# Two loops of a two-layer attention kernel written out: rows of layer 0, frames and chunks of layer 1

## The chip, the cores and the metric

The kernel runs on one core of a Trainium2 chip. The metric is the device time of one execution in microseconds (us); lower is better. The core has five engines with instruction streams of their own: TensorE (PE, matrix products; its weight loads are listed as PEld), VectorE (DVE), ScalarE (ACT), GpSimd (POOL) and SyncE (SP), which here issues nearly all DMAs. The engines wait for each other through semaphores.

## The reference, cut to what matters

The input is `x`, 8 frames of 128 channels on a 96 x 96 grid, and a picture `rgb` with the same channels. Layer 0 lets each position attend to its neighbours in all frames, layer 1 lets each position of a frame attend to the whole frame, pooled by two:

```
# layer 0: theta, phi, g are 1x1 convolutions of x to 64 channels
keys   = theta(x) at the 17 offsets of two 3x3 windows (dilation 1 and 3), all 8 frames
y      = softmax(phi(x) . keys) @ g(x) at the same places
y_rgb  = the same places of rgb, weighted by relu(a(x) + b(rgb)), a rank-one score
x1     = x + W(y) + W_rgb(y_rgb)
# layer 1, frame by frame, 9216 queries and 2304 pooled keys
q      = theta(x1);  k, v = maxpool2(phi(x1)), maxpool2(g(x1))
out    = x1 + batchnorm(W(softmax(q k) v))
```

All is in float32; products are made of parts in shorter types with a correction term for what the short type leaves out (`probs_low`, `k_lo`, `w_out_lo`).

## The kernel before

A first part (`rgb_fields`, to about 80 us) prepares the picture. It is not touched, and neither are its loops.

**Layer 0** works on one image row after another, 96 in all, and in a row on six tiles of 16 columns (TILES). Per tile TensorE makes scores (L466), VectorE adds a mask and takes the maximum (L761, with L764), ScalarE the exponential (L680), GpSimd the low part of it (L845), TensorE turns both (L555, L562) and, three tiles behind, multiplies them by the values (L477, L482); VectorE divides and adds up (L775, L778, L782). Besides, each row brings the convolutions for a row four ahead: at its first tile TensorE runs the g convolution (`conv_g`, L423) on the tile `x_lead`, as soon as its load has landed; VectorE adds the bias (`g_sum`, L738), GpSimd and ScalarE split it in three parts, the last of them VectorE's L747, a few tiles later. SP's queue then has for each row, in this order: the store of the parts to HBM (`layer_g`, L330), a wait for that store, the read back with overlapping windows (`g_far`, L334, 720 KB), the load of a later row for the queries (`x_row`, L317, 384 KB), the load of the next `x_lead` (L313, 384 KB), which must wait for the convolutions that read its buffer, the store of a finished row (`layer_out`, L383), and five small windows of the picture (L323). All of these go through one DMA queue.

`rows_loop` (L298) gives each engine the same `step` for a row. Rows 0 and 1 and the last four are written out; the 90 between are a hardware loop (`Fori`) of ten passes with nine rows in each (RING, the depth of the ring of rows in SBUF). In the loop the row number is in a register: the count that a wait wants and the address of a DMA are computed from it by the engine before it is used. `step(r, rb, it, r_st)` gets the row (a register expression in the loop), a row number with constant remainder for choosing buffers, the pass, and the row as a constant or None.

**Layer 1** takes eight frames, each in 18 chunks of 512 queries (QC) against 18 tiles of 128 keys. TensorE makes a score twice, once in the form that the maximum is taken from, for the chunk to come (`mx_ps`, L1148, reduced by VectorE, L1439), and once turned, for the exponential (`st_ps`, L1174 and L1176; ScalarE, L1339; the low part on GpSimd or VectorE, L1028), and multiplies by the values (`o_ps`, L1191). The inner chunks also make keys and values of the next frame. At a chunk's end the output is turned (L1199) and convolved (L1204, L1205); at a frame's end this is done for the last chunk at once (`chunk.end`), since no other chunk of the frame follows behind which it could be put.

`chunk_loop` (L1031) gives the order for each engine: a hardware loop over frames; in it three chunks written out, a hardware loop of four passes with three chunks each (UNROLL), three chunks written out, and `chunk.end`. Two functions ask by `isinstance(i, int)` whether the chunk is one of the written-out ones.

```
L1033            with eng.Fori(0, frames) as b:
L1036                with eng.Fori(1, GROUPS - 1) as it:
```

Of the kernel before, what the change touches and what calls it, by code (L numbers as in the profile page):

```python
# [17 lines left out]
HEIGHT = WIDTH = 96  # L18
# [8 lines left out]
RING = 9  # L27
STRIP_COLS = 4
STRIP_KEYS = (STRIP_COLS + 6) * FRAMES
QC = 512  # L30
UNROLL = 3
# [134 lines left out]
def layer0(nc, x_dram, gr_dram, g_dram, x1_dram, identity_dram, mask_dram, rgb_mask_dram,  # L166
# [19 lines left out]
    FIRST, LAST = 2, 4  # L186
    LIFT = 12 * math.log(2.0)

    with ExitStack() as ctx:
# [96 lines left out]
        stored = [sem(f"stored0{u}") for u in range(R3)]  # L286
# [10 lines left out]

        def rows_loop(eng, step):  # L298

            for r in range(FIRST):  # L300
                step(r, r, 0, r)
            with eng.Fori(0, (HEIGHT - FIRST - LAST) // RING) as it:
                for j in range(RING):
                    step(it * RING + (FIRST + j), FIRST + j, it, None)
            for r in range(HEIGHT - LAST, HEIGHT):
                step(r, r, 0, r)

        block = ctx.enter_context(nc.Block())
# [561 lines left out]
def layer1(nc, frames, x_dram, out_dram, g_w, g_b, theta_w, theta_b, phi_w, phi_b, W_w, W_b,  # L870
# [12 lines left out]
    CHUNKS = POS // QC  # L883
    GROUPS = CHUNKS // UNROLL
# [9 lines left out]
    KV_SLOTS = (14, 16)  # L894
# [15 lines left out]
    with ExitStack() as ctx:  # L910
# [6 lines left out]
        x_sb = sb("x_sb", [P, 2, POS])  # L917
# [89 lines left out]
        def parts_of(kt):  # L1007

            return range(min(kt, PART_SLOTS) * PARTS // PART_SLOTS, min(kt + 1, PART_SLOTS) * PARTS // PART_SLOTS)

        def uses_before(b, i, u):


            if isinstance(i, int):
                at = START_USES + i * PARTS + (NCONV if i >= UNROLL else 0)
                return b * FRAME_USES + at, at
            at = START_USES + UNROLL * (PARTS - USES) + u * USES
            return b * FRAME_USES + chunk_group[0] * (UNROLL * USES) + at, at

        chunk_group = [None]  # L1020
# [10 lines left out]
        def chunk_loop(eng, chunk):  # L1031


            chunk.start()
            with eng.Fori(0, frames) as b:
                for u in range(UNROLL):  # L1036
                    chunk(b, b * CHUNKS + u, u, u, u == 0, False)
                with eng.Fori(1, GROUPS - 1) as it:
                    chunk_group[0] = it
                    for u in range(UNROLL):  # L1040
                        chunk(b, b * CHUNKS + it * UNROLL + u, it * UNROLL + u, u, False, False)
                for u in range(UNROLL):
                    i = CHUNKS - UNROLL + u
                    chunk(b, b * CHUNKS + i, i, u, False, i)
                chunk.end(b)

        block = ctx.enter_context(nc.Block())
# [45 lines left out]
        @block.gpsimd  # L1093
        def _(pool):
            pool.sem_inc(res_ready, CREDIT)
            for u in range(UNROLL):
                pool.sem_inc(stored[u], 16)

            def residual(b, g, i, u):
                pool.wait_ge(z_ready, g + 2)  # L1100
                pool.wait_ge(stored[u], (b * GROUPS + i // UNROLL + 1) * 16 if isinstance(i, int)
                             else (b * GROUPS + i[0] + 1) * 16)
                pool.tensor_tensor(res[:, u, :], z_sb[:, u, :],
                                   x_sb[:, bass.ds(b % 2, 1), bass.ds(i * QC if isinstance(i, int)
                                                                      else i[0] * (UNROLL * QC) + i[1] * QC, QC)]
                                   .rearrange("p a n -> p (a n)"), ALU.add).then_inc(res_ready, 1)

            def chunk(b, g, i, u, first, last):
                before = (u + UNROLL - 1) % UNROLL
                for kt in range(KT):  # L1110
                    if by_pool(kt):
                        low_parts(pool, kt, g, low_pool)
                    if kt == 10 and not first:
                        residual(b, g - 1, chunk.before(i, u), before)

            def end(b):
                residual(b, (b + 1) * CHUNKS - 1, CHUNKS - 1, UNROLL - 1)

            def before(i, u):

                if isinstance(i, int):
                    return i - 1
                return (chunk_group[0] - 1, UNROLL - 1) if u == 0 else (chunk_group[0], u - 1)

            chunk.start, chunk.end, chunk.before = lambda: None, end, before
            chunk_loop(pool, chunk)

        @block.tensor
        def _(pe):
# [77 lines left out]
            def chunk(b, g, i, u, first, last):  # L1207
# [4 lines left out]
                for kt in range(KT):  # L1212
# [14 lines left out]
                    for part in parts_of(kt):  # L1227
                        max_scores((u + 1) % UNROLL, part, uses + used, at + used,
                                   k_next if i_st == CHUNKS - 1 else k_hi)
                        used += 1  # L1230
                    if not isinstance(i, int) and kt in KV_SLOTS:
                        if u == 0:
                            pe.wait_ge(x_loaded, (b + 2) * (16 * XLOADS))
                        n = u * len(KV_SLOTS) + KV_SLOTS.index(kt)
                        per_group = UNROLL * len(KV_SLOTS)
                        conv_kv((b + 1) % 2, (chunk_group[0] - 1) * (per_group * CONV) + n * CONV,
                                uses + used, at + used)
                        used += 1
# [164 lines left out]
        def _(dve):  # L1403
# [103 lines left out]
            def chunk(b, g, i, u, first, last):  # L1507
                i_st = None if isinstance(last, bool) else i
                uses, at = uses_before(b, i, u)
                used = 0  # L1510
                for kt in range(KT + 1):
                    if kt == LAG - 0 and not first:
                        divide(g - 1)
                    if kt > 0 and not by_pool(kt - 1):
                        low_parts(dve, kt - 1, g, low_dve)
                    if kt < KT:
                        for part in parts_of(kt):
                            reduce_max(part, uses + used, at + used)
                            used += 1
                    if kt == 8 and not first:  # L1520
                        low_y(g - 1)
                    if kt == 12:
                        low_q((u + 2) % UNROLL, g + 2)
                    if kt == 13:
                        finish_max(uses + PARTS)
                    if kt == 16:
                        low_max((u + 1) % UNROLL, g + 1)
                    if not isinstance(i, int) and kt in KV_SLOTS:
                        n = u * len(KV_SLOTS) + KV_SLOTS.index(kt)
                        per_group = UNROLL * len(KV_SLOTS)  # L1530
                        pool_kv((chunk_group[0] - 1) * (per_group * CONV // 4) + n * (CONV // 4), uses + used, at + used)
                        used += 1
                    if i_st == CHUNKS - 3 and kt == 14:
                        bias_v(uses + PARTS)
                    if i_st == CHUNKS - 3 and kt == 17:
                        bound_v(0, b + 2)
                    if i_st == CHUNKS - 2 and kt == 14:
                        bound_v(1, b + 2)
                    if i_st == CHUNKS - 2 and kt == 17:
                        factor_v(b + 2)  # L1540
# [95 lines left out]
```

## Time and profile before

| what | value |
|---|---|
| time, median of 3 runs | 5948.47 us (5945.62 to 5964.03) |
| the profiled execution, its own time | 5972.37 us |
| its span in the trace | 5969.9 us |
| mean granted clock of TensorE | 0.966 |
| TensorE busy | 5486.2 us, 92% |
| VectorE busy | 4750.5 us, 80% |
| ScalarE, GpSimd busy | 3498.8 us (59%), 2930.9 us (49%) |
| packets of the instruction queue (q8) | 552, 9.04 MB |

The profile is one execution. Layer 0's rows run from about 130 to 2418 us of it, layer 1 from about 2456 us to the end. A time in the trace is counted from the start of the span. An engine's wait is listed with what ended it; "issue" means that nothing which the profile shows ended it. Register and branch instructions, and those that issue a DMA, do not count as busy. The granted clock is a share of TensorE's full speed, whose two levels are 1.2 and 2.4 GHz.

### The profile page before, as it was taken

The page shows a single profiled execution, that of the slowest core. Times are in us where ns is not written, and L with a number is a line of the kernel's source. Part 1 is how long each engine was busy: PE and PEld are TensorE (multiplying, and loading weights), DVE is VectorE, ACT ScalarE, POOL GpSimd, SP SyncE. Part 2 cuts the span into 40 slices and gives each one's busy share as a digit, 9 for nine tenths or more (in the row PEclk, how much of TensorE's full clock was granted, in tenths as well). Part 3 has the DMA queues.
Part 4 walks back from the last instruction along what each step waited for, and adds up shares of the span by engine and source line. Part 5 has one row for each costly group of instructions (what it writes and reads, how often), then busy time and mean ns, then how long its engine had stood idle before and what let it go on. Part 6 is the DMA issues. An engine that isn't in the chain of part 4 may idle for free.

```text
span 5969.9 us, 216283 instructions
## 1 busy us (share of the span) xinstructions
PE 5486.2 (92%) x76678; PEld 3907.5 (65%) x77246; DVE 4750.5 (80%) x9870; ACT 3498.8 (59%) x6706; POOL 2930.9 (49%) x3129
## 2 busy tenths in 40 slices
PE   5989888989988989799999999999999999999999
PEld 3666666666666666466666666666666666666666
DVE  2667666666666666698899889899899889899888
ACT  1666566656666666355655655656656556556556
POOL 1334333334333334255555555555555556556555
PEclk8999999999999999799999999999999999999999
DMA  5544455444544444200100100100100100100000
GB/s 127 104 100 105 96 104 108 99 99 101 106 105 100 101 103 88 74 14 11 44 12 11 44 13 11 44 11 13 44 11 11 44 13 11 44 11 13 13 11 13
DMA packets 608096, 326.25 MB, mean 55 GB/s; under 512 B 571707, under 2 KB 573161, under 8 KB 602985
## 3 DMA queue, kind: packets, MB, share of 16 engines
q1 hardware_dynamic: 607273, 314.98, 22.4%
q8 instruction: 552, 9.04, 0.7%
q14 instruction: 271, 2.22, 0.1%
HBM read 206.63 MB, written 108.28 MB: 53 GB/s over the span
## 4 chain that ended last, share of the span: by engine, by line
PE 33%; DVE 17%; issue 8%; ACT 1%; DVEq 1%; DMA 0%; SPq 0%; ACTq 0%; POOL 0%; POOLq 0%
DVE part_max L1439 11%; PE o_ps L1191 9%; PE st_ps L1176 7%; PE mx_ps L1148 5%; PE st_ps L1174 4%; PE mx_ps L1155 2%; PE m_ps L1139 2%; DVE probs_low L1028 2%; DVE y_hl L1471 2%; PE m_ps L1204 1%; PE m_ps L1170 1%; DVE o_sb L1461 1%; DVE o_sb L1456 1%; PE m_ps L1205 1%; DVEq L1438 0%
## 5 line engine op out<-in xcount | busy, mean ns | idle before, releaser
L1028 POOL TENSOR_TENSOR probs_low<-probs 128x512 f16<-128x512 f32 x1728 | 1833.7, 1067 | 1469.1 <-ACT probs L1339 1447.9
L1339 ACT ACTIVATE probs<-st_ps 128x512 f32<-128x512 f32 x2592 | 1522.3, 594 | 890.7 <-PE st_ps L1176 881.0
L1439 DVE TENSOR_REDUCE part_max<-mx_ps 128x1 f32<-128x512 f32 (+1 forms) x2900 | 1674.8, 626 | 73.8 <-PE mx_ps L1148 68.9
L1176 PE MATMUL st_ps<-q_hl,k_hi 128*128 128x512 f32 x2592 | 1515.8, 585 | 22.5 <-issue 20.8
L1191 PE MATMUL o_ps<-v_t,probs 128*128 128x129 f16 x10368 | 1328.5, 223 | 8.6 <-DVE o_sb L1461 2.9
L1191 PEld LDWEIGHTS o_ps<-v_t,probs 128*128 128x128 bf16 x10368 | 930.5, 98 | 530.1 <-issue 370.0
L1191 PE MATMUL o_ps<-v_t,probs_low 128*128 128x65 f16 x10368 | 1027.7, 193 | 0.0
L845 POOL TENSOR_TENSOR probs_low<-probs 128x400 f16<-128x400 f32 x576 | 491.6, 854 | 1003.7 <-ACT probs L680 1003.7
L1148 PE MATMUL mx_ps<-k_hi,q_hl 128*128 128x512 f32 (+1 forms) x2720 | 888.8, 384 | 27.4 <-DVE part_max L1439 26.3
L1191 PEld LDWEIGHTS o_ps<-v_t,probs_low 128*128 128x128 f16 x10368 | 861.2, 99 | 43.1 <-issue 43.1
L1028 DVE TENSOR_TENSOR probs_low<-probs 128x512 f16<-128x512 f32 x864 | 801.3, 927 | 86.3 <-ACT probs L1339 81.8
L680 ACT ACTIVATE probs<-neg_s,lifted 128x400 f32<-128x400 f32 x576 | 360.8, 626 | 777.2 <-DVE lifted L764 777.1
L1174 PE MATMUL st_ps<-q_mx,k_lo 128*128 128x512 bf16 x2024 | 775.3, 383 | 6.2 <-DVE q_mx L1449 6.2
L1148 PEld LDWEIGHTS mx_ps<-k_hi,q_hl 128*128 128x128 f32 x2720 | 517.5, 190 | 213.8 <-DVE part_max L1439 111.0
L477 PE MATMUL y_ps<-g_far,p_t 80*32 80x192 bf16 x11520 | 504.4, 253 | 105.4 <-ACT p_t L685 51.7
L466 PE MATMUL s_ps<-th,q_all 128*32 128x240 f32 (+1 forms) x9216 | 532.4, 351 | 45.5 <-issue 43.0
L1176 PEld LDWEIGHTS st_ps<-q_hl,k_hi 128*128 128x128 f32 x2592 | 498.8, 192 | 50.9 <-issue 47.7
L477 PE MATMUL y_ps<-g_far,p_t_low 80*32 80x128 bf16 x11520 | 485.7, 223 | 18.9 <-issue 18.5
L761 DVE CUSTOM_DVE_ANT_0 neg_s<-s_ps,mask 128x400 f32<-128x400 f32 x576 | 329.3, 572 | 214.2 <-PE s_ps L466 198.9
L466 PEld LDWEIGHTS s_ps<-th,q_all 128*32 128x32 f32 x9216 | 246.9, 112 | 362.8 <-issue 268.2
L477 PEld LDWEIGHTS y_ps<-g_far,p_t 80*32 80x32 bf16 x11520 | 338.2, 99 | 175.3 <-issue 157.0
L685 ACT COPY p_t<-t_high_ps 80x640 bf16<-80x640 bf16 x576 | 387.6, 673 | 89.7 <-PE t_high_ps L555 88.9
(161 smaller groups left out, 8527.4 us busy)
## 6 DMA issues: line engine op xcount, KB each, us to landing
g_far<-layer_g SPq DMA_DIRECT2D x96, 720.0 KB, 5.8
x_lead<-in_x_dram SPq DMA_DIRECT2D x96, 384.0 KB, 5.9
x_row<-in_x_dram SPq DMA_DIRECT2D x96, 384.0 KB, 5.5
layer_out<-z_row SPq DMA_DIRECT2D x96, 384.0 KB, 6.5
x_sb<-layer_out SPq DMA_DIRECT2D x32, 1152.0 KB, 9.6
out_dram<-res SPq DMA_DIRECT2D x144, 256.0 KB, 2.0
layer_g<-g_parts SPq DMA_DIRECT2D x96, 288.0 KB, 3.3
gr_win<-rgb_fields_padded SPq DMA_DIRECT2D x480, 33.5 KB
```

The source lines that it names most:

```text
L466: mm = pe.matmul(s_ps[j * STRIP:(j + 1) * STRIP, ct % 2, at * KB:(at + n) * KB], q_all[:, u % R3, c0:c0 + STRIP_COLS, :].rearrange("p c f ...
L477: pe.matmul(y_ps[j * STRIP:(j + 1) * STRIP, 0:parts * CI], p[:, ct % 2, k, j * STRIP:(j + 1) * STRIP], g_far[:, slot, ct * NSTRIPS + j, 0: ...
L680: act.activation(probs[:, ct % RP, :], neg_s[:, ct % 2, :], ACT.Exp, bias=lifted[:, ct % 2:ct % 2 + 1], scale=-1.0, accum_out=sums[:, ct:c ...
L685: act.copy(p_t[:, par, :, :], th_ps[0:KB, 0:BLOCKS * P].rearrange("p (k q) -> p k q", q=P)).then_inc(t_act, 1)
L845: pool.tensor_tensor(probs_low[:, ct % RP, :], probs[:, ct % RP, :], high(probs[:, ct % RP, :]), ALU.subtract).then_inc(low_ready, 1)
L1028: eng.tensor_tensor(probs_low[:, kt % RING_P, :], probs[:, kt % RING_P, :], prob_high(kt), ALU.subtract).then_inc(done, 1)
L1148: pe.matmul(mx_ps[:, at % MX, 0:width], q_hl[:, u, (part // SUBS) * P:(part // SUBS + 1) * P], keys[:, key:key + width], start=True, stop= ...
L1174: pe.matmul(st_ps[:, kt % 2, :], k_lo[:, kt * P:(kt + 1) * P], q_mx[:, u, :], start=True, stop=False)
L1176: pe.matmul(st_ps[:, kt % 2, :], k_hi[:, kt * P:(kt + 1) * P], q_hl[:, u, :], start=False, stop=True).then_inc(st_done, 1)
L1191: mm = pe.matmul(out, part[:, q * P:(q + 1) * P], v, start=(kt == 0 and q % 2 == 0 and n == 0), stop=(kt == KT - 1 and n == 1), skip_group ...
L1339: act.activation(probs[:, kt % RING_P, :], st_ps[:, kt % 2, :], ACT.Exp).then_inc(exp_done, 1)
L1439: dve.tensor_reduce(part_max[:, part:part + 1], mx_ps[:, at % MX, 0:min(SUB, KEYS - part % SUBS * SUB)], AX.X, ALU.max).then_inc(mx_reduce ...
```

## The change

`rows_loop` and `chunk_loop` become loops of the program that writes the instructions: 96 steps, and 8 x 18 chunks, stand one after another in each engine's stream. Row, frame and chunk numbers are then constants, and so are the counts of all waits and the addresses of all DMAs that came from them. The question of whether a chunk is one of the first or last three, which picks the work in it, is asked of its number (`at_edge`). Work, buffers, and the order of the work on each engine stay. The loops of `rgb_fields` and the loop in which SP issues the stores of layer 1's results stay too. All lines of layer 0 behind the loop move up by 5, those of layer 1 by 12 or so.

```
         def rows_loop(eng, step):

-            for r in range(FIRST):
-                step(r, r, 0, r)
-            with eng.Fori(0, (HEIGHT - FIRST - LAST) // RING) as it:
-                for j in range(RING):
-                    step(it * RING + (FIRST + j), FIRST + j, it, None)
-            for r in range(HEIGHT - LAST, HEIGHT):
+            for r in range(HEIGHT):
                 step(r, r, 0, r)
...
+        def at_edge(i):
+            return i < UNROLL or i >= CHUNKS - UNROLL
+
         def uses_before(b, i, u):

-            if isinstance(i, int):
+            if at_edge(i):
...
             chunk.start()
-            with eng.Fori(0, frames) as b:
-                for u in range(UNROLL):
-                    chunk(b, b * CHUNKS + u, u, u, u == 0, False)
-                with eng.Fori(1, GROUPS - 1) as it:
-                    chunk_group[0] = it
-                    for u in range(UNROLL):
-                        chunk(b, b * CHUNKS + it * UNROLL + u, it * UNROLL + u, u, False, False)
-                for u in range(UNROLL):
-                    i = CHUNKS - UNROLL + u
-                    chunk(b, b * CHUNKS + i, i, u, False, i)
+            for b in range(frames):
+                for i in range(CHUNKS):
+                    chunk_group[0] = i // UNROLL
+                    chunk(b, b * CHUNKS + i, i, i % UNROLL, i == 0, i if i >= CHUNKS - UNROLL else False)
                 chunk.end(b)
...
-                    if not isinstance(i, int) and kt in KV_SLOTS:
+                    if not at_edge(i) and kt in KV_SLOTS:
```

How the streams change is seen on SP, in a row of layer 0. Before, in the loop (ISA rows are register work and waits, names after "waits" are semaphores):

```order
L330 ISA [waits g_ready]
L330 DMA layer_g<-g_parts 96x1536
L332 ISA
L334 ISA [waits g_stored]
L334 DMA g_far<-layer_g 80x24x192
L392 ISA
L317 ISA [waits z_ready0]
L317 DMA x_row<-in_x_dram 128x8x96
L378 ISA
L379 ISA [waits th_done]
L313 ISA [waits g_done]
L313 DMA x_lead<-in_x_dram 128x8x96
```

and after:

```order
L325 DMA layer_g<-g_parts 96x1536 [waits g_ready,g_high]
L329 DMA g_far<-layer_g 80x24x192 [waits g_stored]
L312 DMA x_row<-in_x_dram 128x8x96 [waits z_ready0]
L308 DMA x_lead<-in_x_dram 128x8x96 [waits g_done,th_done]
L378 DMA layer_out<-z_row 128x8x96 [waits z_ready0]
```

The DMAs keep their order and their semaphores; the rows between them are gone. On VectorE, in the tile of layer 0 that ends with the last part of g, before:

```order
L47 ISA x2
L761 ISA neg_s,neg_max<-s_ps,mask 128x400 [waits exp_done0,s_done,zeroed0]
L761 ISA neg_max 128x1
L763 ISA
L764 TENSOR_SCALAR lifted<-neg_max 128x1 [waits s_masked]
L774 ISA
L775 RECIPROCAL factor<-sums 128x3 [waits exp_done0]
L776 ISA
L777 ISA [waits inverted0]
L778 TENSOR_TENSOR y_sb<-y_ps,factor 128x256 [waits pv_done0]
L781 ISA
```

and after:

```order
L756 ISA neg_s,neg_max<-s_ps,mask 128x400 [waits exp_done0,s_done,zeroed0]
L756 ISA neg_max 128x1
L759 TENSOR_SCALAR lifted<-neg_max 128x1 [waits s_masked]
L770 RECIPROCAL factor<-sums 128x3 [waits exp_done0]
L773 TENSOR_TENSOR y_sb<-y_ps,factor 128x256 [waits pv_done0,inverted0]
L777 TENSOR_REDUCE y_sb<-y_sb 128x64 [waits y_divided]
```

Here too the register rows are gone and the operations stand as they did. On TensorE, at the end of a frame of layer 1, before (the stream jumps back to the loop's head here):

```order
L1204 MATMUL m_ps<-y_hl,w_out_hi 128x512 [waits yt_low]
L1205 MATMUL m_ps<-y_hl,w_out_lo 128x512
L1035 REGISTER_ALU
L1035 COMPARE_AND_BRANCH
L910 UNCONDITIONAL_BRANCH
```

and after, where the next frame's first chunk follows:

```order
L1192 MATMUL m_ps<-y_hl,w_out_hi 128x512 [waits yt_low]
L1193 MATMUL m_ps<-y_hl,w_out_lo 128x512
L1162 MATMUL st_ps<-q_mx,k_lo 128x512 [waits klo_ready,khi_ready,maxrow_low]
L1164 MATMUL st_ps<-q_hl,k_hi 128x512
L1136 MATMUL mx_ps<-k_hi,q_hl 128x512 [waits mx_reduced,v_ready,q_low]
```

The branch is gone, and the scores of the next frame stand right behind the output convolution.

## Rows read from the trace of the kernel before

**Rows 1.** The page: busy time of the engines, and the instruction queue (packets, MB, share).
```profile
PE 5486.2 (92%) x76678; PEld 3907.5 (65%) x77246; DVE 4750.5 (80%) x9870; ACT 3498.8 (59%) x6706; POOL 2930.9 (49%) x3129
...
q8 instruction: 552, 9.04, 0.7%
```
**Rows 2.** Waits: engine, line, waited for: us in total, times, longest us.
```profile
PE mb_ps L423 <- DMA x_lead<-in_x_dram: 65.5, 72, 7.1
...
PE s_ps L466 <- issue: 43.0, 9, 5.1
...
PE st_ps L1176 <- issue: 20.8, 7, 3.2
```
**Rows 3.** Windows: us; PE, PEld, DVE, ACT, POOL busy; clock, DMA share, GB/s.
```profile
151.08:172.24 21.16, 20.53 (x478) 15.40 (x478) 16.10 (x48) 14.82 (x35) 9.49 (x14) 1.00 0.42 82
172.24:2341.67 2169.43, 1951.18 (x43020) 1444.32 (x43020) 1480.34 (x4320) 1329.66 (x3061) 847.34 (x1171) 0.95 0.49 102
...
459.19:482.16 22.97, 20.73 (x478) 15.28 (x478) 16.44 (x50) 14.75 (x35) 9.52 (x14) 1.00 0.53 111
527.37:553.14 25.77, 23.61 (x478) 17.50 (x478) 16.49 (x49) 14.90 (x35) 9.50 (x14) 0.87 0.46 97
576.29:604.59 28.30, 21.64 (x490) 16.05 (x494) 16.39 (x49) 14.84 (x35) 10.07 (x15) 0.96 0.62 130
...
2938.30:2943.80 5.50, 5.48 (x13) 3.37 (x14) 2.97 (x5) 2.92 (x5) 2.08 (x2) 0.50 0.87 287
```
**Rows 4.** PE timeline: start us, us, instruction, [idle before <- releaser].
```profile
463.40 1.57 PE L423 MATMUL mb_ps<-w_g,x_lead 128*96 128x64 f32 x16 [0.91 <-DMA x_lead<-in_x_dram]
...
482.67 0.27 PE L477 MATMUL y_ps<-g_far,p_t 80*32 80x192 bf16 x4 [0.68 <-ACT p_t L685]
...
483.81 0.27 PE L477 MATMUL y_ps<-g_far,p_t 80*32 80x192 bf16 x4 [0.40 <-issue]
...
486.18 1.49 PE L423 MATMUL mb_ps<-w_g,x_lead 128*96 128x64 f32 x15 [0.91 <-DMA x_lead<-in_x_dram]
```
**Rows 5.** Timeline of SP's queue: row 1 (written out), then a loop row.
```profile
163.34 0.34 SPq L330 DMA_DIRECT2D layer_g<-g_parts  x1
166.26 0.32 SPq L334 DMA_DIRECT2D g_far<-layer_g  x1
...
473.21 0.36 SPq L330 DMA_DIRECT2D layer_g<-g_parts  x1
476.72 0.32 SPq L334 DMA_DIRECT2D g_far<-layer_g  x1
```
**Rows 6.** The chain that ended last, at a frame's end: start us, us, what.
```profile
2929.03 2.90 issue
...
2935.30 3.02 issue
```
**Rows 7.** DVE timeline there.
```profile
2927.98 2.60 DVE L1495 SCALAR_TENSOR_TENSOR k_lo<-kv_raw,cols,k_next 64x2304 bf16<-64x2304 f32 x1
```
**Rows 8.** DVE timeline of layer 0: row 1 (written out), then a loop row.
```profile
159.99 0.57 DVE L761 CUSTOM_DVE_ANT_0 neg_s<-s_ps,mask 128x400 f32<-128x400 f32 x1 [0.17 <-issue]
...
162.59 0.67 DVE L747 TENSOR_TENSOR g_parts<-g_rest 96x512 bf16<-96x512 f32 x1
...
469.60 0.57 DVE L761 CUSTOM_DVE_ANT_0 neg_s<-s_ps,mask 128x400 f32<-128x400 f32 x1
...
472.34 0.67 DVE L747 TENSOR_TENSOR g_parts<-g_rest 96x512 bf16<-96x512 f32 x1
```
**Rows 9.** PE timeline: the same matmul in three successive passes of layer 1's loop.
```profile
3026.11 0.60 PE L1170 MATMUL m_ps<-ident,neg_max 128*1 128x128 f32 x4
...
3097.53 0.60 PE L1170 MATMUL m_ps<-ident,neg_max 128*1 128x128 f32 x4
...
3168.89 0.60 PE L1170 MATMUL m_ps<-ident,neg_max 128*1 128x128 f32 x4
```
**Rows 10.** DMA view, 2957 to 3070 us: queue: packets, MB, share.
```profile
q8 instruction: 10, 0.16, 0.6%
```

More of the change, by code:

```diff
@@ L1100, in residual @@
                 pool.wait_ge(z_ready, g + 2)
-                pool.wait_ge(stored[u], (b * GROUPS + i // UNROLL + 1) * 16 if isinstance(i, int)
-                             else (b * GROUPS + i[0] + 1) * 16)
+                pool.wait_ge(stored[u], (b * GROUPS + i // UNROLL + 1) * 16)
                 pool.tensor_tensor(res[:, u, :], z_sb[:, u, :],
-                                   x_sb[:, bass.ds(b % 2, 1), bass.ds(i * QC if isinstance(i, int)
-                                                                      else i[0] * (UNROLL * QC) + i[1] * QC, QC)]
+                                   x_sb[:, bass.ds(b % 2, 1), bass.ds(i * QC, QC)]
                                    .rearrange("p a n -> p (a n)"), ALU.add).then_inc(res_ready, 1)
@@ L1119, in before @@
             def before(i, u):
-                if isinstance(i, int):
-                    return i - 1
-                return (chunk_group[0] - 1, UNROLL - 1) if u == 0 else (chunk_group[0], u - 1)
+                return i - 1
             chunk.start, chunk.end, chunk.before = lambda: None, end, before
@@ L1527, in chunk @@
                         low_max((u + 1) % UNROLL, g + 1)
-                    if not isinstance(i, int) and kt in KV_SLOTS:
+                    if not at_edge(i) and kt in KV_SLOTS:
                         n = u * len(KV_SLOTS) + KV_SLOTS.index(kt)
```

## The prediction

> **What bounds the kernel now.** Read the page first: TensorE (PE) is busy 92% of the span [rows 1], so a change that removes no matmul can only win in the other 8%. The list of waits shows which of that has to do with the loops [rows 2]: 43.0 us in 9 pieces before the first scores L466 (nine back edges of the row loop; its tenth pass leaves it), 20.8 us in 7 pieces before L1176 (the frame loop's seven back edges), and 65.5 us in 72 pieces in which the convolution L423 waits for the DMA of x_lead.
>
> Layer 0 is then read by windows [rows 3]. Rows 2 to 91 take 2169.43 us, 24.1 each, at a mean granted clock of 0.95. Three rows show what that mean is made of. An ordinary row takes 22.97 us at full clock, 2.24 of it without PE work. A row in which TensorE's clock fell to its lower level, 1.2 GHz, for a while takes 25.77 (clock 0.87): +2.8. A row with a back edge takes 28.30: +4.8 to 5.3. With nine of the last and, by their lengths, 23 of the second, 90 x 22.9 + 43 + 23 x 2.8 = 2168: the sum closes, and 22.9 is the ordinary row.
>
> What sets 22.9 is seen by following one row around. TensorE starts the g convolution at 463.40, the moment x_lead lands [rows 4]; SP issues the store of its result (L330) at 473.21 and the read back (L334) at 476.72 [rows 5]; behind that in the DMA engines stand x_row and x_lead, and the next convolution starts at 486.18, on the landing of x_lead [rows 4]. That is 9.81 + 3.51 + 9.46 = 22.78 us: the row is **a cycle through DMA**, and PE waits 0.91 in it. Yet PE has little to spare. Row 1 is written out already in the kernel before, with constants, and waits for no load: 21.16 us [rows 3].
>
> Layer 1 is bound by PE itself. Its chunks follow each other back to back. Only at a frame's end do 2.90 and 3.02 us of "issue" stand in the chain that ended last [rows 6]. The first has work behind it: VectorE runs 2.60 us of L1495 from 2927.98 [rows 7] and then what y_sb needs. The second has none, and is the back edge.
>
> **The change, part by part.** *Back edges of layer 0.* The nine waits go, 43.0 us [rows 2]; nothing else is late there, because rows after it run on as others do. The bound from below is the row's own: one such row ends 5.3 us above an ordinary one [rows 3], so 43 to 48. I take **-43**.
>
> *Registers on the row's cycle.* In the loop each wait or address that depends on the row is computed; the order shows SP's L330, L334, L317 and L313 each with its register row before, and without after. Compare the loop's row with the static row 1, stage by stage. VectorE from the mask L761 to L747: 2.74 in the loop (469.60 to 472.34), 2.60 static (159.99 to 162.59) [rows 8]. L747 to SP's L330: 0.87 and 0.75 [rows 5, 8]. L330 to L334: 3.51 and 2.92 [rows 5], but DMA time is in this, and row 1 has less DMA traffic; the register part should be as in the stage before, 0.12. The third stage is DMA queueing and has nothing to lose. So 0.14 + 0.12 + 0.12 = 0.38, with a little in TensorE's and GpSimd's share of the first stage 0.4 a row; the bounds are 0.2 (only the SP part counts, rest hidden) and 0.14 + 0.12 + 0.59 = 0.85 (row 1's store time is kept). 90 x 0.4: **-36** (-18 to -76). The ordinary row becomes 22.5.
>
> *Registers beside the cycle.* At a row's start TensorE stands 0.68 and then 0.40 us before L477 in the loop, the second for "issue", its own instruction stream [rows 4]. Written out, this shortens PE's own row, from about 22.1 (22.97 less the 0.91 of waiting) to 21.16 [rows 3, 4], but the cover is the DMA cycle: PE only waits longer before L423. Direct gain **0**. If the cover were gone it would be 0.9 a row; that is a rival below.
>
> *Clock falls.* They cost 23 x 2.8 = 64 us now. Two things move them. PE's idle time in an ordinary row drops from 2.24 to about 22.5 - 20.7 = 1.8 us, and row 1, idle for 0.63 us, has clock 1.00 [rows 3]: fewer falls. But what is left sits in one piece: 22.5 - 21.2 = 1.3 us before L423 in place of 0.91. Nothing in the trace shows a row with one piece of that length and no others. I take about half of them gone, **-30**; the bounds are -64 (none left) and, where the longer piece decides, a loss (third rival).
>
> *Back edges of layer 1.* Seven times 3.0 us: **-21** [rows 2]. y_hl's work before it stays. Behind the gap PE runs at half clock for another 5.5 us, 2938.30 to 2943.80 [rows 3], which costs 2.7; some of it is due to the 2.90 that remains. Of 7 x 2.7 = 19 I take **-8** (0 to -19). ScalarE's table load and its own back edges lie beside these gaps, and add nothing.
>
> *Chunks of layer 1, and the inner loop.* Three chunks, one pass of the inner loop, take 71.42 us (3026.11 to 3097.53) and 71.36 (3097.53 to 3168.89) [rows 9], to 0.1 us, with full queues of matmuls in front of every register operation: **0** (0 to -3 for all groups).
>
> *Fetching straight code.* The loops' bodies are now read from memory once each rather than jumped back to. Such first reading is in the trace too: from 2957 to 3070, when the bodies of layer 1's loop are reached anew, the instruction queue had 10 packets [rows 10]. The pass that begins in this stretch is 0.06 us longer than the next [rows 9], 0.006 us a packet. The whole run before had 552 packets [rows 1], and the written-out code is read once, so **0** (0 to +3).
>
> Sum: -43 - 36 - 30 - 21 - 8 = -138 on the profiled execution's 5972.4 (span 5969.9): 5834. That execution lies 0.4% above the median of the runs, 5948.47; by the same ratio the median becomes **5811 us**, -2.3%.
>
> **The rivals.** *Only the edges go.* If the row's cycle is held by DMA queueing, a store issued 0.4 earlier waits 0.4 longer, and clock falls stay. For it: the third stage, 9.46 of 22.78, is pure queueing. Against: it hangs on the issue of L334. Then -43 - 21 = -64: 5884.
>
> *PE's own row takes over.* If x_lead lands before PE asks for it, rows take 21.2 as row 1 does: 90 x (24.1 - 21.2) = 261, with 29 for layer 1 -290: 5660. It needs 1.7 us off the cycle where I count 0.4; only row 1's shorter store and a lighter DMA load speak for it.
>
> *The clock falls in every row* (the slower side). The PE's wait collects into one piece before L423, 1.3 us or more. If such a piece brings the clock down, each row pays 2.8: 90 x 2.8 - 64 = +188 against -43 - 36 - 29 = -108, so +80: 6052, or 6028 as a median. It decides from (64 + 108) / 2.8 = 61 rows of 90. For it: the ordinary row's 0.91 is already near the point, since a quarter of the rows fall. Against: the total of idle time shrinks, and the gaps at L477 that stood beside the long one vanish.
>
> *A pass's first work is late by itself.* If the waits at the back edges belong to the work that begins a pass, not to the jump, they stay, at up to 5.1 and 3.2 us [rows 2], and only -36 - 30 = -66 is left: 5883. Against: rows 0, 1 and 92 on, outside the loop, have the same work and no such wait; the nine waits of [rows 2] stand at the edges alone. Beside it stands the Trainium skill, "Advanced Engine Details and Errata", section "Control Flow Timing": about 108 ns for a compare-and-branch, 51 ns for a branch-always. By that, an estimate from that page, 16 edges hold no more than 3 us, and this rival's 5883 would become some 5880. The trace does not agree, if the waits of [rows 2] are the jumps'.
>
> *Fetching is not hidden.* If each of some 550 packets cost 0.25 us, the whole gain is gone: 5948. The passes of layer 1 [rows 9, 10] show a fortieth of that.
>
> That the change does nothing of the sort can be excluded: the order has no row of a loop's branch left in layers 0 and 1, other than SP's loop of stores.
>
> **How the numbers follow.** Forecast 0.60; only the edges 0.16; PE's row 0.08; clock in every row 0.09, or in some 60 of the rows, which comes out even, 0.03; late first work 0.02; fetching 0.02. Its own range comes from the bounds: least 43 + 18 + 0 + 21 = 82, most 48 + 76 + 64 + 43 = 231, so 5741 to 5867. The range reaches to the first rival and a little past it: 5740 to 5892. Faster by over 0.3%, about what a measurement of this kernel can tell from no change: 0.60 + 0.16 + 0.08 + 0.02, less 0.01 for their edges: 0.85; within 0.3%: 0.05; slower: 0.10.
>
> **What would show it.** The profile after should have no "issue" wait of 5 us before the scores and none of 3 us at a frame's start; a row window of some 22.5 us, PE waiting 1.2 to 1.4 us before the g convolution, x_lead still its releaser, 90 rows in about 2060 us at a mean clock of 0.97 or more. I am wrong if rows are still 22.9 (first rival), if that wait is gone (second), if the mean clock of the rows is under 0.92 (third), or if waits of "issue" stand at places all over layer 1 (fourth).

## The result

The changed kernel takes 5800.93 us (median of 4 runs, 5796.10 to 5817.06); the kernel before, on the same chip, 5954.77. The ratio is 0.9738, with a 95% interval from 0.9718 to 0.9757: 2.6% faster. The forecast was 5811, in a range of 5740 to 5892. The profiled execution has 5817.06 us, the longest of the four, 0.3% over the median, with a span of 5814.9, and it is read against the 5972.37 of the one before.

The page of after, busy times and the instruction queue (packets, MB, share), answers [rows 1]; the waits answer [rows 2]:

```profile
PE 5401.6 (93%) x76678; PEld 3885.0 (67%) x77246; DVE 4724.6 (81%) x9870; ACT 3476.9 (60%) x6699; POOL 2924.2 (50%) x3129
...
q8 instruction: 616, 10.09, 0.8%
```

```profile
PE mb_ps L418 <- DMA x_lead<-in_x_dram: 125.4, 88, 5.5
...
PE m_ps L1187 <- issue: 23.3, 8, 2.9
```

The "issue" waits before the scores and at the frames' starts, 43.0 and 20.8 us, are no longer in the list. The wait for x_lead has grown from 65.5 to 125.4 us, as a whole rather than in one place: 88 rows have it. The 2.9 us at a frame's end have stayed.

The window of after over rows 2 to 91 of layer 0 answers the second line of [rows 3], with its columns:

```profile
175.03:2222.91 2047.88, 1880.95 (x43020) 1421.90 (x43020) 1448.58 (x4320) 1316.53 (x3061) 843.70 (x1171) 0.97 0.51 108
```

The rows take 2047.9 us in place of 2169.4, 22.75 each. From the first chunk of layer 1 to the end it is 3435.2 in place of 3467.3 us. So layer 0 gave 121.5 us and layer 1 gave 32.1; the forecast had 109 and 29.

That is close, but one row of layer 0 shows that the way there was not the one told. The timeline of TensorE (two starts of the g convolution) and of SP between them, in after:

```profile
711.24 0.95 PE L418 MATMUL mb_ps<-w_g,x_lead 128*96 128x64 f32 x9 [0.72 <-DMA x_lead<-in_x_dram]
...
720.76 0.33 SPq L325 DMA_DIRECT2D layer_g<-g_parts  x1
723.32 0.32 SPq L329 DMA_DIRECT2D g_far<-layer_g  x1
726.71 0.39 SPq L312 DMA_DIRECT2D x_row<-in_x_dram  x1
727.20 0.80 SPq L308 DMA_DIRECT2D x_lead<-in_x_dram  x1
...
733.07 0.61 PE L418 MATMUL mb_ps<-w_g,x_lead 128*96 128x64 f32 x5 [1.13 <-DMA x_lead<-in_x_dram]
```

From convolution to store 9.52 us ([rows 4, 5]: 9.81), from store to read back 2.56 (3.51), from there to the next convolution 9.75 (9.46). The middle stage lost far more than the 0.12 us that registers were given, and the last one gave a part of it back. What needs explaining is this stage, and why its gain does not all arrive.

### The profile page after: what moved, and what is told of

Same layout as the page of the kernel before. It is cut to its first block, busy times and chain, and to the rows that moved or that the text cites. A ratio compares the mean times of both kernels' runs of the same rounds, so it can differ in the third digit from the quotient of the medians.

```text
span 5814.9 us, 184085 instructions
## 1 busy us (share of the span) xinstructions
PE 5401.6 (93%) x76678; PEld 3885.0 (67%) x77246; DVE 4724.6 (81%) x9870; ACT 3476.9 (60%) x6699; POOL 2924.2 (50%) x3129
## 4 chain that ended last, share of the span: by engine, by line
PE 32%; DVE 26%; issue 1%; ACT 1%; DMA 0%; SPq 0%; POOL 0%; POOLq 0%; ACTq 0%
DVE part_max L1427 15%; PE o_ps L1179 8%; PE st_ps L1164 7%; PE mx_ps L1136 5%; PE st_ps L1162 4%; DVE probs_low L1026 4%; PE mx_ps L1143 2%; PE m_ps L1127 2%; DVE y_sb L1453 2%; DVE y_hl L1459 2%; PE m_ps L1192 1%; PE m_ps L1158 1%; DVE o_sb L1449 1%; DVE o_sb L1444 1%; PE m_ps L1193 1%
## 5 line engine op out<-in xcount | busy, mean ns | idle before, releaser
L472 PE MATMUL y_ps<-g_far,p_t 80*32 80x192 bf16 x11520 | 485.9, 250 | 46.4 <-ACT p_t L680 44.0
L472 PE MATMUL y_ps<-g_far,p_t_low 80*32 80x128 bf16 x11520 | 466.4, 222 | 3.3 <-issue 3.3
```

The costliest lines, as they stand in the source:

```text
L472: pe.matmul(y_ps[j * STRIP:(j + 1) * STRIP, 0:parts * CI], p[:, ct % 2, k, j * STRIP:(j + 1) * STRIP], g_far[:, slot, ct * NSTRIPS + j, 0: ...
```

## Experiments

Where a stage is given for all rows of a run, it is a median over rows 8 to 89, worked out from the same timelines; "ordinary" rows are those in which the clock did not fall and no back edge stands, from one g convolution to the next. Where rows are counted or added up over a whole run, they are windows as in [rows 3], from one row's first mask on VectorE (L761) to the next row's ("mask to mask").

**One layer at a time.** e1 has layer 0's rows written out and layer 1's loops kept, e2 the other way round.

```diff
 e1, layer 0
-            with eng.Fori(0, (HEIGHT - FIRST - LAST) // RING) as it:
...
+            for r in range(HEIGHT):
                 step(r, r, 0, r)
 e2, layer 1
-            with eng.Fori(0, frames) as b:
...
+            for b in range(frames):
+                for i in range(CHUNKS):
```

> Layer 0's rows written out, layer 1's loops kept. Theory A, that the gains of the two layers are separate sums: rows 2 to 91 take 2048 us as in the changed kernel (2169 before), layer 1 stays at its 433 us a frame, and the time is 120 to 126 us under the kernel before, some 5830. Rival, that part of the gain belongs to both together (code that is shared or fetched by both): a gain under 100 or over 140 us.

> Layer 1's frames and chunks written out, layer 0's loop kept. Theory A: layer 1 from its first chunk to the end takes 3435 us in place of 3467, layer 0 its 24.1 us a row, the time is about 32 us under the kernel before, some 5920. Rival: the gain of layer 1 in the changed kernel came from its other start: under 15 us.

e1: 5839.10 us, ratio 0.9812 (0.9777 to 0.9847), or -112 us; its rows take 2032.2 us. e2: 5921.69 us, 0.9954 (0.9938 to 0.9971), or -29; layer 1 takes 3435.4 us. Together -141, where both at once gave -154 by the medians: within the intervals the layers add up, though e1's time fell a little less than expected. e2 has another use. Its layer 0 is the loop of before, and takes 2129.53 us in this execution, 40 less than in the profile of before. Of its rows that neither hold a back edge nor follow one, 16 have a fall of the clock, and 24 there; the falls cost 36 and 69 us. So a single profile of the loop is uncertain by 2% in its rows, mostly by the falls.

**What shortened the store?** In e3 SyncE alone has its rows written out; the others keep the loop.

```diff
-            rows_loop(sp, step)
+            rows_loop(sp, step, written_out=True)
```

> The kernel before, with the rows written out on SyncE alone; the four other engines keep their loop. Theory A, that the store of g lands earlier in the changed kernel (2.8 us after its issue, 3.4 before) because TensorE's instruction packets no longer fall on it in every row: SyncE's own part is 0.15 us at the wait and about 0.1 at each of two issues, so the ordinary row falls by 0.2 to 0.35 us, the store still lands 3.3 to 3.4 us after its issue, back edges stay, and the time is 15 to 30 us under the kernel before. Rival B, that SyncE's register work itself makes the stage long: the store lands 2.8 us after its issue, rows fall by 0.75 us, and the time is 60 to 70 us under the kernel before.

5935.52 us, 0.9981 (0.9961 to 1.0001), not told apart from no change. The wait behind the landing falls from 0.17 to 0.02 us, as forecast, but the store still lands 3.40 us after its issue. SyncE's registers are not what made the stage long.

The DMA view shows what is. The queues between the store's issue and its landing, in the row of [rows 5], and in the row of after shown above:

```profile
q1 hardware_dynamic: 112, 0.29, 30.1%
q8 instruction: 1, 0.02, 1.8%
q14 instruction: 1, 0.01, 0.6%
...
layer_g<-g_parts SPq DMA_DIRECT2D x1, 288.0 KB, 3.3
```

```profile
q1 hardware_dynamic: 112, 0.29, 38.8%
...
layer_g<-g_parts SPq DMA_DIRECT2D x1, 288.0 KB, 2.5
```

A block of instructions is a packet of 16 KB that takes 0.9 to 1.6 us of one DMA engine; the store is spread over 16 of them, tells its landing in 16 steps and has landed with the last. In rows 8 to 89 of before 15 of the steps are there 2.58 us after the issue on average, and the last after 3.35; in the rows of after that have no packet beside the store, after 2.38 and 2.55. It is the last step that is late, as it would be with one of the engines held up. In the loop's rows 2 to 91 queue q8 has 378 packets, some 18 of them at the back edges: four to a row, so that they come at the same places in each. One began half a microsecond or so behind the store's issue, and all of rows 8 to 89 had it. Written out, without register work, it is 346 packets, 3.8 to a row, and they drift: 53 of the 82 rows had one beside the store (2.90 us on average), 29 had none (2.55 us).

Two experiments move TensorE's packets and leave the work as it is: in the kernel before, 128 (e5) or 64 (e6) instructions that wait for a semaphore long raised are put ahead of TensorE's layer 0 (two of the waits written make one instruction).

```diff
+            for _ in range(256):
+                pe.wait_ge(consts, 16 * NCONST)
             for t in range(LEAD):
                 pe.wait_ge(lead_loaded[t % R3], 16 * (t // R3 + 1))
```

> The kernel before with 128 waits that are long fulfilled put in front of TensorE's layer 0; nothing else changes, but each block of TensorE's instructions begins 128 instructions later in its code. In the loop of the kernel before, a packet of instructions (16 KB, about 1 us) begins 0.5 to 0.8 us after SyncE's issue of the store of g in each row, and the store lands after 3.2 to 3.4 us; where no packet falls on it, it lands after 2.55 (changed kernel). Theory A, that the packet delays the store: 128 instructions are about 2.9 us of a row, the packet falls before the store and the next one behind it, the store lands after 2.5 to 2.7 us, the ordinary row falls from 22.65 to 21.9 to 22.2 us and the time by 40 to 70 us. Rival D, that the store is slower in the loop for another reason: it still lands after 3.2 to 3.4 us and the time stays within 15 us.

> The same with 64 such waits, about 1.4 us of a row. Theory A: the packet begins some 0.7 us before the store's issue and is partly over when the store's data moves; the store lands after 2.6 to 3.0 us, a gain of 20 to 50 us. Rival D: no difference.

In e5 the store lands after 2.57 us, in e6 after 2.76: the packet is the cause, and it is TensorE's, since only TensorE's code was moved. But the time hardly follows: 5925.41 us, 0.9958 (0.9938 to 0.9978), and 5935.16, 0.9977 (0.9958 to 0.9995), -24 and -14 us where 40 to 70 and 20 to 50 were expected. The ordinary row is 22.58 us in e5 and 22.80 in e6, and in three executions of the loop 22.66 (before), 22.61 (e2) and 22.81 (e10). A row of e5, TensorE and SP:

```profile
547.79 1.40 PE L423 MATMUL mb_ps<-w_g,x_lead 128*96 128x64 f32 x14 [1.42 <-DMA x_lead<-in_x_dram]
...
557.60 0.36 SPq L330 DMA_DIRECT2D layer_g<-g_parts  x1
560.35 0.32 SPq L334 DMA_DIRECT2D g_far<-layer_g  x1
563.91 0.39 SPq L317 DMA_DIRECT2D x_row<-in_x_dram  x1
564.69 0.39 SPq L313 DMA_DIRECT2D x_lead<-in_x_dram  x1
...
570.38 1.32 PE L423 MATMUL mb_ps<-w_g,x_lead 128*96 128x64 f32 x13 [1.36 <-DMA x_lead<-in_x_dram]
```

The read back goes out 12.56 us after the convolution, 13.32 in [rows 4, 5]; x_row goes out after 16.12, and x_lead after 16.90: no earlier than in the kernel before (16.90 in its ordinary rows). x_row waits for `z_ready`, which VectorE raises, and x_lead stands behind it in SP's queue. **There are two chains** from one convolution to the next x_lead: one through the store and the read back, which fills the DMA engines that x_lead must pass; one through VectorE's finished half row, x_row's wait and the two issues. In the loop they end nearly together. Either one shortened alone leaves the other.

e9 shortens both in the loop, e3's edit and e5's at once.

> Both of two earlier edits at once: SyncE's rows written out, and 128 fulfilled waits in front of TensorE's layer 0 so that no instruction packet falls on the store of g; four engines keep the loop. Alone, the first left the ordinary row at 22.62 us and the second at 22.71 (kernel before 22.63 to 22.74). Theory F, that x_lead lands behind the later of two chains of nearly equal length, one through the store and the read back of g, one through z_ready and the issues of x_row and x_lead: the first edit shortened only the second chain by 0.42, the second only the first by 0.67, and both together shorten the row, to 22.2 to 22.4 us; 25 to 50 us under the kernel before. Rival G, that the transfers behind the read back simply take the DMA engines until then (neither chain matters): 22.6 to 22.7 us.

5882.14 us, 0.9903 (0.9872 to 0.9934): -58 by the ratio, where 25 to 50 were expected. The ordinary row is 22.31 us. Alone, the two edits left it at 22.62 and 22.58, within what the three executions of the loop differ by; together they took 0.3 to 0.5 off it. The load of x_lead shows both chains: in ordinary rows it is issued 16.90 us after the convolution before and lands 5.71 later; in e3 it is issued after 16.46, but takes 6.11; in e5 after 16.93, and takes 5.63; in e9 after 16.51, and takes 5.62. So an earlier issue gains only when the read back is early too. The times alone do not prove it: by the ratios, -11 and -25 add up to -36, and the intervals leave room for that. And in the profiled execution only 5 rows away from the edges have a fall (16 to 24 in those of the loop), which is a part of the gain. The window of its rows 2 to 91, with nine back edges in it, and SP's timeline in one row:

```profile
174.49:2243.84 2069.35, 1879.39 (x43020) 1390.38 (x43020) 1480.79 (x4320) 1325.96 (x3061) 848.48 (x1171) 0.98 0.48 107
```

```profile
696.16 0.33 SPq L334 DMA_DIRECT2D layer_g<-g_parts  x1
698.72 0.32 SPq L338 DMA_DIRECT2D g_far<-layer_g  x1
702.50 0.39 SPq L321 DMA_DIRECT2D x_row<-in_x_dram  x1
702.98 0.53 SPq L317 DMA_DIRECT2D x_lead<-in_x_dram  x1
```

x_lead follows x_row after 0.48 us, where it was 0.77 in the loop: the register rows between them.

e11 asks for VectorE's part of the second chain: the changed kernel, with VectorE's rows in the old loop.

```diff
-            rows_loop(dve, step)
+            rows_loop(dve, step, written_out=False)
```

> The changed kernel with layer 0's rows in the old loop on VectorE alone. Theory F: VectorE's registers stand in the chain from the g convolution to z_ready, 15.95 us in the loop and 15.45 written out; with them back the chain to x_lead's issue is 16.4 us in place of 16.0, ordinary rows are 22.4 to 22.6 us (22.0 to 22.1 in the changed kernel), and VectorE's nine back edges add 1 to 4 us each: 45 to 80 us over the changed kernel. Rival H, that VectorE waits for TensorE's results in any case and its registers are hidden: rows of 22.0 to 22.1, under 20 us.

5869.73 us, ratio to before 0.9883 (0.9851 to 0.9914): 69 us over the changed kernel by the times, 86 by the two ratios, so rival H's 20 us falls. But the ordinary rows grew less than theory F had it: away from the edges they take 22.2 us (22.07 in the changed kernel), 0.1 more in place of 0.3 or more, and the half row is ready after 15.63 us (15.46). Most is in the nine back edges, at which VectorE stands for 4.2 us each. Its waits from 300 to 2260 us of e11:

```profile
DVE neg_s L765 <- issue: 37.9, 9, 5.0
```

From mask to mask the nine rows in which VectorE jumps take 28.4 us on average, but the rows behind them 18.8: VectorE is late once and catches up. The pair is 3 us longer than two ordinary rows, and by the starts of the convolution 1.5. So a back edge on an engine that is not the bound cost 1.5 to 3 us here, as theory F had it, and less than the 4.8 to 5.3 of the edges of [rows 3]. In the two traces rows 2 to 91 differ by 40 us, of which nearly 30 is in the edges (these two executions lie 35 us apart, not 69).

**Back edges alone.** e7 keeps all registers and makes two passes of 45 rows from ten of nine.

```diff
-            with eng.Fori(0, (HEIGHT - FIRST - LAST) // RING) as it:
-                for j in range(RING):
-                    step(it * RING + (FIRST + j), FIRST + j, it, None)
+            with eng.Fori(0, 2) as it:
+                for j in range(5 * RING):
+                    step(it * (5 * RING) + (FIRST + j), FIRST + j, it, None)
```

> The kernel before with the row loop as two passes of 45 rows in place of ten of nine: one back edge in place of nine, all registers as before. Theory A: the eight edges less give 8 x 4.8 = 38 us; ordinary rows stay at 22.6 to 22.7 us; the time falls by 30 to 45 us (less, if rows without an edge let the clock fall as often). Rival A2, that the edges' waits are made up elsewhere (x_lead lands meanwhile): under 15 us.

5893.32 us, 0.9902 (0.9869 to 0.9935): -56, where 30 to 45 were expected, with 39 at the near end of the interval, so at least the 38 that eight edges were given. Its packets fall at other places too (the store lands after 2.94 us on average), but ordinary rows, 22.6 to 22.9 us, did not become shorter by that.

**Take the load out of the row's way.** x_lead's buffer has long been free when its load is issued. e4 is the changed kernel with each of these loads one row earlier in SP's queue; e8 does the same in the loop (SP alone written out, as in e3).

```diff
-                if t + R3 < LEAD:
+                if t + R3 < LEAD + 1:
...
-                if r_st is None or r_st + LEAD < HEIGHT:
-                    sp.wait_ge(th_done, r * 2 + 4)
-                    sp.wait_ge(g_done, r + 2)
-                    load_lead(r + LEAD, (rb + LEAD) % R3)
+                if r_st is None or r_st + LEAD + 1 < HEIGHT:
+                    sp.wait_ge(th_done, r * 2 + 6)
+                    sp.wait_ge(g_done, r + 3)
+                    load_lead(r + LEAD + 1, (rb + LEAD + 1) % R3)
```

> The changed kernel, with each load of x_lead issued one row earlier on SyncE's queue (its buffer has long been free). Theory A, that the row is a cycle through the landing of x_lead: the wait before the g convolution vanishes, rows become TensorE's own 21.2 us, and with the waits the falls of the clock go (26 rows of 90 now, under 5 then): rows 2 to 91 take about 1910 us and the time is 130 to 145 us under the changed kernel, some 5665. Rival C, that another transfer of the same queue (the read back of g, or x_row) is late right behind it: a new wait of 0.5 to 1 us a row at the values or the phi convolution, and a gain of 0 to 70 us.

> The kernel before, SyncE's rows written out and its loads of x_lead issued a row earlier; the other four engines keep the loop. With x_lead no longer late, rows are TensorE's own, and the registers that the row's DMA cycle hides become visible. Theory A: rows of 21.3 to 21.7 us in place of the 20.6 that written-out rows take in this form, 4.8 us more at each of nine edges, few falls of the clock: 60 to 100 us for the registers and 43 for the edges over the changed kernel with early loads (5620), so 5735 to 5790 with layer 1's 30. Rival: registers cost TensorE nothing, rows of 20.7: 5690 to 5700.

e4 takes **5619.90 us**, ratio to the kernel before 0.9443 (0.9411 to 0.9476), 181 under the changed kernel, and is the fastest of all. The wait for x_lead is gone from the list of waits. The window of its rows:

```profile
167.89:2023.27 1855.38, 1808.93 (x43020) 1380.85 (x43020) 1446.36 (x4321) 1315.99 (x3061) 844.40 (x1171) 1.00 0.56 119
```

20.62 us a row; TensorE works in 1808.93 of the 1855.38 us, at a granted clock of 1.00. It gained more than expected: row 1 was not TensorE's own time after all, with its 21.16 us. Why it took 0.5 more was not followed up.

e8 takes 5846.32 us, 0.9824 (0.9793 to 0.9855), 56 us over the far end of what was expected. Waits and window of its rows:

```profile
PE s_ps L470 <- issue: 57.0, 9, 6.7
```

```profile
167.22:2217.92 2050.70, 1888.33 (x43020) 1413.38 (x43020) 1479.20 (x4320) 1327.97 (x3061) 847.51 (x1171) 0.97 0.51 108
```

The difference to e4's rows is 195 us. From mask to mask, ordinary rows are 21.5 us on average against 20.6, 0.9 us for registers, as 90 rows some 80. The nine rows with a back edge are 7.9 us longer than that, 71 us, of which the edges themselves wait for 57; a fall of the clock follows each. The rest, some 40 us, is nearly all falls in 12 other rows, in a kernel that never waits for x_lead. So with the load out of the way, the loops cost more (226 us from e8 to e4) than they do in the kernel before (154).

**Layer 1's frames.** e10 writes out the frames and keeps the inner loop.

```diff
-            with eng.Fori(0, frames) as b:
+            for b in range(frames):
```

> Layer 1's loop over frames written out, its inner loop over groups of three chunks and layer 0's loop kept. Theory A: of the 32 us that writing out layer 1 saves, the frame edges hold about half: from the last chunk of a frame to the first of the next 56.2 us become 53.5 to 54, the inner chunks stay at 23.75 (the registers of the inner loop are kept), the first and last three lose their 0.1 to 0.2 us with the frame's register; 17 to 25 us in all. Rival: the inner chunks fall to 23.67 too (then it is not their registers), 30 us or more.

5916.45 us, 0.9962 (0.9942 to 0.9982): -27 by the medians, -23 by the ratio; in the trace layer 1 takes 3444.4 us, 22.9 under before. Two starts of the same matmul, one pass of the inner loop apart, first in e10, then in after:

```profile
2999.26 0.60 PE L1170 MATMUL m_ps<-ident,neg_max 128*1 128x128 f32 x4
...
3070.54 0.60 PE L1170 MATMUL m_ps<-ident,neg_max 128*1 128x128 f32 x4
```

```profile
2897.81 0.60 PE L1158 MATMUL m_ps<-ident,neg_max 128*1 128x128 f32 x4
2968.83 0.60 PE L1158 MATMUL m_ps<-ident,neg_max 128*1 128x128 f32 x4
```

71.28 us with registers in the inner loop, 71.02 without (71.36 to 71.42 in [rows 9]): 0.26 us a pass, 32 passes, 8 us. Nearly all of the difference between 3444.4 and 3435.2 is in that.

## Why the prediction held, and where it did not

The sum was near, 109 us forecast for layer 0 and 121.5 measured, but three of its terms were off and cancelled in part; that is luck. By windows from mask to mask, the rows of before are 90 ordinary ones of 22.74 us, 54 us more for the nine back edges and 69 for falls elsewhere; those of after are 90 of 21.97 and 71 for falls. So the edges gave 54, the ordinary rows 69, and the falls took 2.

*Back edges of layer 0, -43.* Right in kind, and worth more. The nine waits are gone. A fall of the clock began 2 to 5 us after the start of each of them, and so the row with an edge took 28.7 us on average, 6.0 over an ordinary one: 54 us. e7 gives at least 39 for eight.

*Registers on the row's cycle, -36.* Mis-sized, and for a wrong reason. Ordinary rows became 0.6 to 0.8 us shorter (22.66 to 22.07 by the median from convolution to convolution, 22.74 to 21.97 by the mean from mask to mask), 53 to 69 us in all, near the far bound of 76. The step that failed is the one that followed the row along a single chain: "The third stage is DMA queueing and has nothing to lose." That stage holds the second chain, through VectorE's half row, `z_ready`, and two issues on SP. Its parts, by the medians of ordinary rows: the half row is ready 15.95 us after the convolution before and 15.46 after; from there to x_row's issue 0.17 and 0.02; from x_row to x_lead 0.78 and 0.49; against that, 0.10 more from landing to convolution and 0.26 more from x_lead's issue to its landing. The sum is -0.57, and the row became 0.59 shorter. VectorE's registers were counted up to the store alone, at 0.14; those behind it, on the way to the half row, got no term. With them back (e11) the half row is ready 0.17 later, a third of the difference; the rest was not taken apart.

The first chain shortened by more, 1.2 us: 0.3 us up to the store (0.26 and a little were forecast), and 0.9 from store to read back, of which 0.16 is SP's register row (0.12 was forecast). The rest, some 0.75, came by chance: it is the instruction packet that no longer falls on the store each time (e5). The prediction asked what packets cost in layer 1, where TensorE is the bound, and found 0.006 us each [rows 9, 10]. In layer 0 they cost DMA time where a transfer is awaited, and that was not asked.

*Clock falls, -30.* Wrong: away from the edges they did not become fewer. Of the rows that neither hold a back edge nor follow one, 24 have a fall in before (16 in e2 and 20 in e10, which run the same loop), and 26 in after (21 in e1). They cost 69 us (36, 49), and in after 71 (62). What went are the falls behind the edges, and they are in the 54. The third rival's mechanism is real, short of its point: in after, TensorE waits 1.35 us before the convolution (0.75 before). A fall began near the end of the wait (0.4 us ahead of it to 2 us behind) in none of the 35 waits under 1.2 us, 2 of 21 between 1.2 and 1.5, and 22 of 33 above. But in before, where the gaps at L477 [rows 4] stand close to it, 16 falls began close to waits under 1.2 us (1.5 us ahead of their end to 0.4 behind), so the length of this wait is not all that counts. When the waits are taken out (e4), no row has a fall. The 61 rows from which this rival would have decided were not near.

*Back edges of layer 1, -21 - 8, and chunks, 0.* The sum is right (-32 in the traces, -29 in e2's time), its parts are not. The chain of after at a frame's end, to be read beside [rows 6]:

```profile
2804.69 2.91 issue
2807.60 1.05 PE m_ps L1187 x4
...
2810.18 0.80 PE m_ps L1192
2810.98 0.43 PE m_ps L1193
2811.40 0.88 PE st_ps L1164
```

The 2.91 have stayed and the 3.02 are gone: scores follow the convolution. From the last chunk of a frame to the first of the next it was 56.30 us and is 53.70 (starts of the same matmul, at 2901.27 and 2957.57 before, 2776.14 and 2829.84 after). Over all seven edges it is 16 us (392.1 to 376.0), where 21 and 8 were forecast. The other 16 came from the chunks, whose register work was not as free as two passes of equal length made it look: what is the same in both passes does not show in their difference.

*Fetching, 0.* Right as a stall: no waits of "issue" in layer 1's chunks, 616 packets in place of 552.

*The rivals.* "Only the edges go" falls with the ordinary rows of after and with e9; but the falls stayed, as it said, and its premise, that the last stage swallows an earlier store, is what e5 shows for one edit alone. "PE's own row takes over" did not come by this change, but it is what e4 makes, at 20.6 us and not 21.2. That the waits belong to a pass's first work falls with after itself: the same work stands there without them. The trace of before says it directly too. Its branches, by line (number, then shortest, median and longest ns):

```profile
L302 PEldq COMPARE_BRANCH  x10: 83/4920/5276, 384.4 to 2340.1; - x10
L302 DVEq COMPARE_BRANCH  x10: 60/68/68, 385.4 to 2341.1; - x10
...
L1035 PEldq COMPARE_BRANCH  x8: 76/3697/3898, 2934.2 to 5963.8; - x8
...
L1038 PEldq COMPARE_BRANCH  x32: 76/214/245, 2642.2 to 5885.6; - x32
```

On TensorE the branch itself lasts 4.3 to 5.3 us at each of the nine jumps of the row loop (L302) and 3.4 to 3.9 at those of the frame loop (L1035); the shortest, which leaves the loop, takes 0.08. The 63.8 us of waits that went are theirs, and the estimate of 3 us for 16 edges does not hold here. The jumps of the inner loop (L1038) take 0.2 us. Why they are so much cheaper no run shows.

Last, a slip in the sums: the near end of the prediction's own range, 5741, was not carried over to the median as its far end was; it would be 5718. Nothing hangs on it.

## What to carry to other kernels

When an engine waits for a DMA, follow back what the DMA waited for, and then everything else that stood ahead of it in its queue: two chains of nearly equal length hide each other's gains, and an edit on one of them shows little until the other is cut too. A cost that every pass of a loop has alike is seen only against the same work written out. And when registers are taken off a chain, look whether its last load could simply be issued earlier: on top of the written-out loops that was worth 181 us, more than the 154 of writing them out. In the loop, with SyncE alone written out (e8), it was worth 103: the two help each other.

## What was not expected of the hardware

Instruction packets get in the way of data on the DMA engines. One 16 KB packet of about 1 us, at the wrong moment, made a 288 KB store land 3.35 us after its issue in place of 2.55. In the loop, with four packets to a row, one came at the same moment in every row, and 128 idle instructions ahead of the loop moved it away (2.57 us). Back edges made TensorE wait 4.8 us on average in layer 0 (6.0 with the fall of the clock behind them), 3.0 in layer 1, and 6.3 in e8, where it did not wait for x_lead; those of layer 1's inner loop took 0.2. Whether the falls that remain in after would go with a wait under 1.2 us alone, rather than none, was not tried.
